# A two-layer kernel whose prelude is reordered batch by batch: LoRA mixing ahead of the layer norm's transposes

**Profile.** One profiled execution on the slowest core, in us unless ns is written; L12 is line 12 of the kernel. 1 busy time (PEld: TensorE's weight loads), 2 busy tenths in 40 slices (PEclk: granted clock), 3 DMA queues, 4 the chain that ended last, 5 costly groups with the idle time before them and its releaser, 6 DMA issues. The chain is left out here.

```text
span 2749.8 us, 41402 instructions
## 1 busy us (share of the span) xinstructions
PE 2683.6 (98%) x14090; PEld 2299.0 (84%) x14090; DVE 1761.2 (64%) x2670; ACT 1748.2 (64%) x2614; POOL 649.5 (24%) x393
## 2 busy tenths in 40 slices
PE   8999999999999999969999999999999999998999
PEld 6888888888888888857888888888888888886777
DVE  4455555555555555566777777777777777775665
ACT  2666666666666666637777787777777787772332
POOL 4433333333333333321111111110111111102331
PEclk9999999999999999989999999999999999999999
DMA  2211111111111111010000000000000000003221
GB/s 115 100 53 49 56 58 49 49 57 58 58 58 58 58 58 58 28 51 8 32 31 31 31 31 31 16 14 31 31 31 31 31 31 31 8 15 107 92 92 46
DMA packets 40064, 128.40 MB, mean 47 GB/s; under 512 B 5280, under 2 KB 5408, under 8 KB 39648
## 3 DMA queue, kind: packets, MB, share of 16 engines
q1 hardware_dynamic: 40032, 128.00, 13.4%
HBM read 125.88 MB, written 2.10 MB: 47 GB/s over the span
## 5 line engine op out<-in xcount | busy, mean ns | idle before, releaser
L47 PE MATMUL pQK<-xT_hi,w_hi 128*128 128x512 f32 x1024 | 409.2, 400 | 4.3 <-DVE xT_lo L117 2.0
L49 PE MATMUL pQK<-xT_hi,w_lo 128*128 128x512 f32 x1024 | 401.7, 392 | 0.0
L48 PE MATMUL pQK<-xT_lo,w_hi 128*128 128x512 f32 x1024 | 400.6, 391 | 0.0
L47 PE MATMUL pV<-wv_hi,xT_hi 128*128 128x256 f32 x1024 | 292.8, 286 | 0.0
L49 PE MATMUL pV<-wv_hi,xT_lo 128*128 128x256 f32 x1024 | 289.6, 283 | 0.0
L48 PE MATMUL pV<-wv_lo,xT_hi 128*128 128x256 f32 x1024 | 289.5, 283 | 0.0
L967 POOL TENSOR_TENSOR w_lo<-raw,w_hi 128x512 fp32r<-128x512 f32 x64 | 82.0, 1302 | 764.2 <-ACT w_hi L999 764.2
L507 POOL TENSOR_TENSOR sq_acc<-sq_acc,sq 128x512 f32<-128x512 f32 x64 | 82.6, 1291 | 761.1 <-ACT sq L563 761.1
L47 PEld LDWEIGHTS pQK<-xT_hi,w_hi 128*128 128x128 f32 x1024 | 193.8, 189 | 42.4 <-issue 3.1
L49 PEld LDWEIGHTS pQK<-xT_hi,w_lo 128*128 128x128 f32 x1024 | 193.5, 189 | 41.8
L627 DVE TENSOR_TENSOR pr<-pS,decay 128x512 f32<-128x512 f32 (+1 forms) x128 | 73.9, 619 | 238.7 <-PE pS L49 236.5
(11 more groups left out here) (220 smaller groups left out, 7225.4 us busy)
## 6 DMA issues: line engine op xcount, KB each, us to landing
raw<-in_w SPq DMA_DIRECT2D x32, 768.0 KB, 4.4
raw_v<-in_v SPq DMA_DIRECT2D x32, 512.0 KB, 5.3
raw_o<-in_o SPq DMA_DIRECT2D x32, 512.0 KB, 4.2
raw<-in_w SPq DMA_DIRECT2D x32, 512.0 KB, 5.8
sw<-in_sum_w SPq DMA_DIRECT2D x32, 336.0 KB, 2.9
sm<-in_sum_m SPq DMA_DIRECT2D x32, 336.0 KB, 3.4
acc<-in_fw SPq DMA_DIRECT2D x14, 512.0 KB, 3.6
acc<-in_fm SPq DMA_DIRECT2D x14, 512.0 KB, 4.5
```

Source lines behind the costliest of these rows:

```text
L47: nc.tensor.matmul(dst, a_hi, b_hi, start=first, stop=False)
L48: nc.tensor.matmul(dst, a_hi, b_lo, start=False, stop=False)
L49: return nc.tensor.matmul(dst, a_lo, b_hi, start=False, stop=last)
```

**Timings so far.**

| what | value |
|---|---|
| time, median of 3 runs (lowest, highest) | 2754.05 us (2753.82, 2757.01) |
| profiled execution, own time | 2751.62 us |
| its span | 2749.8 us |
| TensorE matmul busy | 2683.6 us (98%) |
| VectorE busy | 1761.2 us (64%) |
| ScalarE busy | 1748.2 us (64%) |
| GpSimd busy | 649.5 us (24%) |
| mean granted TensorE clock | 0.992 |
| prelude, first to last start of a TensorE matmul | 7.43 to 70.54 us |

**Reference program.**

```python
x = L0_attn_hidden_states                       # 2 x 512 x 512
xn = _layernorm(x)
x = x + _L0_attn_ref(xn, ...) + _L0_ffn_ref(xn, ...)
xn = _layernorm(x)
x = x + _L1_attn_ref(xn, ...) + _L1_ffn_ref(xn, ...)

def _L0_ffn_ref(x, gate, kernel, bias, lora_A, lora_B, lora_A_shared, lora_B_shared):
    base_out = x @ kernel + bias
    A_eff = einsum('bn,nri->bri', gate, lora_A)     # 8 groups, 16 LoRAs, rank 32
    B_eff = einsum('bn,nor->bor', gate, lora_B)
    Ax = einsum('bri,bti->btr', A_eff, x)
    delta = einsum('bor,btr->bto', B_eff, Ax)
    Ax_s = einsum('ri,bti->btr', lora_A_shared, x)
    delta = delta + einsum('or,btr->bto', lora_B_shared, Ax_s)
    return base_out + delta
```

**Patch.** The shared pair is loaded first, the second batch's tokens behind the dense kernel. On TensorE both halves of A's mixing follow the shared pair, then come the first batch's transposes, B's mixing, the first batch's projection, and the second batch's transposes between it and the first two products; the second projection follows the fourth product. The second batch's transposes go through the banks of pQK, pV and pG. VectorE and ScalarE take the second batch's layer norm between the first batch's steps. GpSimd adds the shared product to the dense kernel and splits it in four pieces, and adds the second batch's bias behind the splits for the next stage. `LayerNorm` is cut into methods for this; the layer norm between the layers keeps its order.

```diff
-        norm = LayerNorm(nc, m, sem, ph, "ln0")
+        norm = LayerNorm(nc, m, sem, ph, "ln0", [pS[:, j, :] for j in range(ST)] + [pQK[:, 0, :], pQK[:, 1, :], pV[:], pG[:]])
...
+        shared_bank = (pQK[:, 0, :], pQK[:, 1, :], pV[:], pG[:])
+        ax_bank = (pS[:, 0, :], pS[:, 2, :])
+        base_bank = [pS[:, i, :] for i in (2, 3, 0, 1, 3, 0, 1, 2)]
+
         @block.sync
         def _(sp):
-            for h in range(BATCH):
+            def tokens(h):
                 sp.dma_start(xres[:, h * ST:(h + 1) * ST, :],
                              x_in[h * SEQ:(h + 1) * SEQ, :].rearrange("(j p) n -> p j n", p=P)).then_inc(x_loaded[h], 16)
-                if h == 0:
-                    sp.dma_start(las[:], las_in).then_inc(shared_loaded, 16)
-                    sp.dma_start(lbs[:], lbs_in).then_inc(shared_loaded, 16)
-                    sp.dma_start(ident[:], ident_in).then_inc(ident_loaded, 16)
+
+            sp.dma_start(las[:], las_in).then_inc(shared_loaded, 16)
+            sp.dma_start(lbs[:], lbs_in).then_inc(shared_loaded, 16)
+            tokens(0)
             sp.dma_start(mask[:], mask_in).then_inc(mix_loaded, 16)
             sp.dma_start(gate[:], gate_in).then_inc(mix_loaded, 16)
             sp.dma_start(la, la_in).then_inc(la_loaded, 16)
+            sp.dma_start(ident[:], ident_in).then_inc(ident_loaded, 16)
             sp.dma_start(lb, lb_in).then_inc(lb_loaded, 16)
             sp.dma_start(kern[:], kern_in).then_inc(kern_loaded, 16)
-            sp.dma_start(bias0[:], bias0_in).then_inc(kern_loaded, 16)
+            tokens(1)
+            sp.dma_start(bias0[:], bias0_in).then_inc(bias_loaded, 16)
...
-            pool.wait_ge(kern_loaded, 32)
-            pool.wait_ge(shared_out, DC)
-            nc.gpsimd.tensor_tensor(kern[:], kern[:], shared[:], ALU.add).then_inc(kern_ready, 1)
+            pool.wait_ge(kern_loaded, 16)
+            for c in range(DC):
+                pool.wait_ge(shared_out, c + 1)
+                nc.gpsimd.tensor_tensor(kern[:, c, :], kern[:, c, :], shared[:, c, :], ALU.add).then_inc(kern_ready, 1)
             pool.wait_ge(k_hi, 1)
-            nc.gpsimd.tensor_tensor(kern_lo[:], kern[:], kern_hi[:].bitcast(f32), ALU.subtract).then_inc(k_lo, 1)
-            for j in range(TT):
-                pool.wait_ge(norm.xn_ready, j + 1)
-                nc.gpsimd.tensor_tensor(xres[:, j, :], xres[:, j, :], bias0[:], ALU.add).then_inc(res_ready, 1)
+            for c in range(DC):
+                nc.gpsimd.tensor_tensor(kern_lo[:, c, :], kern[:, c, :], kern_hi[:, c, :].bitcast(f32), ALU.subtract).then_inc(k_lo, 1)
+            pool.wait_ge(bias_loaded, 16)
+            for j in range(ST):
+                add_bias(j)
             split_low0(nc, m, pool, 0, 0)
             split_values_low0(nc, m, pool, 0)
+            for j in range(ST, TT):
+                add_bias(j)
...
+            for c in range(DC - 1):
+                shared_evict(c)
+            norm.deviations(act, 0)
+            shared_evict(DC - 1)
+            for c in range(2):
+                mixed_a_high(c)
+            for j in range(ST):
+                norm.high(act, j)
+            act.wait_ge(kern_ready, DC)
+            nc.scalar.activation(kern_hi[:], kern[:], ACT.Copy).then_inc(k_hi, 1)
+            norm.deviations(act, 1)
+            for c in range(2):
+                mixed_b_high(c)
+            ax_high(0)
+            for j in range(ST, TT):
+                norm.high(act, j)
...
+            ax_high(1)
...
+            dve.wait_ge(x_loaded[0], 16)
+            for j in range(ST):
+                norm.statistics(j)
+            norm.variances(dve, 0)
+            norm.scales(dve, 0)
+            norm.normalise(dve, 0)
+            norm.normalise(dve, 1)
+            mixed_a_low(0)
+            norm.normalise(dve, 2)
+            norm.low(dve, 0)
+            norm.normalise(dve, 3)
+            for j in range(1, ST):
+                norm.low(dve, j)
+            mixed_a_low(1)
+            dve.wait_ge(x_loaded[1], 16)
+            for j in range(ST, TT):
+                norm.statistics(j)
+            norm.variances(dve, 1)
+            norm.scales(dve, 1)
+            norm.normalise(dve, ST)
+            norm.normalise(dve, ST + 1)
+            for c in range(2):
+                mixed_b_low(c)
+            dve.wait_ge(sel_loaded, 16)
+            ax_split(0)
+            norm.normalise(dve, ST + 2)
+            norm.normalise(dve, ST + 3)
+            norm.low(dve, ST)
+            norm.low(dve, ST + 1)
+            add_base(0)
+            norm.low(dve, ST + 2)
+            norm.low(dve, ST + 3)
+            for j in range(1, ST):
+                add_base(j)
+            ax_split(1)
+            for j in range(ST, TT):
+                add_base(j)
...
+                pe.wait_ge(shared_out, c + 1)
...
-            pe.wait_ge(shared_loaded, 32)
-            for c in range(DC):
-                nc.tensor.matmul((pQK[:, 0, :], pQK[:, 1, :], pV[:], pG[:])[c], las[:, c * P:(c + 1) * P], lbs[:],
-                                 start=True, stop=True).then_inc(shared_done, 1)
-            pe.wait_ge(ident_loaded, 16)
-            norm.transposes(pe, 0)
-            pe.wait_ge(shared_out, DC)
-            pe.wait_ge(mix_ready, 1)
-            pe.wait_ge(la_loaded, 16)
-            mixed_a(0)
-            norm.transposes(pe, 1)
-            mixed_a(1)
-            pe.wait_ge(lb_loaded, 16)
-            for c in range(2):
...
-            pe.wait_ge(norm.xlo_done, TT)
-            pe.wait_ge(eff_lo, 2)
-            for b in range(BATCH):
...
+            def project_a(b):
...
-            pe.wait_ge(k_lo, 1)
-            pe.wait_ge(eff_lo, 4)
-            for j in range(TT):
+
+            def base(j):
...
-                if j in (2, 3):
-                    pe.wait_ge(ax_masked, (j - 1) * ST)
-                ge(pe, ffn_added, j - 3)
                 for c in range(DC):
-                    mm3(nc, pS[:, (j + 2) % 4, :], xT_hi[:, c, ts], xT_lo[:, c, ts], kern_hi[:, c, :], kern_lo[:, c, :], c == 0, False)
+                    mm3(nc, base_bank[j], xT_hi[:, c, ts], xT_lo[:, c, ts], kern_hi[:, c, :], kern_lo[:, c, :], c == 0, False)
...
+            pe.wait_ge(shared_loaded, 32)
+            for c in range(DC):
+                nc.tensor.matmul(shared_bank[c], las[:, c * P:(c + 1) * P], lbs[:], start=True, stop=True).then_inc(shared_done, 1)
+            pe.wait_ge(mix_ready, 1)
+            pe.wait_ge(la_loaded, 16)
+            mixed_a(0)
+            mixed_a(1)
+            pe.wait_ge(ident_loaded, 16)
+            for j in range(ST):
+                norm.transposes(pe, j)
+            pe.wait_ge(lb_loaded, 16)
+            mixed_b(0)
+            mixed_b(1)
+            pe.wait_ge(norm.xlo_done, ST)
+            pe.wait_ge(eff_lo, 2)
+            project_a(0)
+            norm.transposes(pe, ST)
+            norm.transposes(pe, ST + 1)
+            pe.wait_ge(k_lo, DC)
+            pe.wait_ge(eff_lo, 4)
+            base(0)
+            norm.transposes(pe, ST + 2)
+            norm.transposes(pe, ST + 3)
+            base(1)
+            pe.wait_ge(ax_masked, ST)
+            base(2)
+            base(3)
+            pe.wait_ge(norm.xlo_done, TT)
+            pe.wait_ge(ffn_added, 1)
+            project_a(1)
+            for j in range(ST, TT - 1):
+                pe.wait_ge(ffn_added, j - 2)
+                base(j)
+            pe.wait_ge(ax_masked, TT)
+            base(TT - 1)
```

More of the change, by code:

```diff
@@ L64, with __init__ @@
 class LayerNorm:
-    def __init__(self, nc, m, sem, stack, name):
-        self.nc, self.m = nc, m
+    def __init__(self, nc, m, sem, stack, name, banks):
+        self.nc, self.m, self.banks = nc, m, banks
         self.stats = stack.enter_context(nc.sbuf_tensor(name + "_stats", [P, TT, 6], f32, align_bytes=LINE))
@@ L84, in turned @@
     def turned(self, j):
[L86 to L93, removed]
-            wait_tile(j)
[L95 to L122, removed]
-        for j in range(ST):
[L124 to L134, removed]
@@ new lines, in turned, with statistics, variances @@
+        return self.banks[j].rearrange("p (c n) -> p c n", c=DC)
+    def statistics(self, j):
+        self.nc.vector.bn_stats(self.stats[:, j, :], self.m.xres[:, j, :]).then_inc(self.stats_done, 1)
+    def variances(self, dve, h):
+        for j in range(h * ST, (h + 1) * ST):
+            dve.wait_ge(self.stats_done, j + 1)
+            self.nc.vector.bn_aggr(self.mv[:, j, :], self.stats[:, j, :]).then_inc(self.mv_done, 1)
+        dve.wait_ge(self.mv_done, (h + 1) * ST)
+        var = self.mv[:, h * ST:(h + 1) * ST, 1]
+        self.nc.vector.tensor_scalar_add(var, var, LN_EPS).then_inc(self.var_ready, 1)
@@ new lines, in scales, with normalise @@
+    def scales(self, dve, h):
+        dve.wait_ge(self.std_ready, h + 1)
+        self.nc.vector.reciprocal(self.rstd[:, h * ST:(h + 1) * ST], self.std[:, h * ST:(h + 1) * ST]).then_inc(self.rstd_ready, 1)
+        dve.wait_ge(self.rstd_ready, h + 1)
```

(143 more changed lines are left out.)

**Effect.** The kernel needs nearly the same time, 0.19% less.

| what | before | after |
|---|---|---|
| median of 15 runs (lowest, highest) | 2753.46 us (2751.04, 2757.01) | 2747.74 us (2745.67, 2750.99) |
| ratio to before, 95% interval | | 0.9981 (0.9973 to 0.9989) |
| profiled execution: own time, span | 2751.62 us, 2749.8 us | 2747.60 us, 2745.8 us |
| TensorE matmul busy | 2683.6 us (98%) | 2684.1 us (98%) |
| first matmul of the linear attention | 71.98 us | 65.91 us |

The kernel became 5.7 us faster (2753.46 - 2747.74), inside the forecast's range and, by a little, within the 0.2% that the forecast held for likeliest. The interval stays clear of 1.

What follows compares the result with a forecast made beforehand. TensorE was taken to bound the kernel, prelude included. Earlier start 3.6 us plus clock 2.3 minus 0.4 given back made 5.5 us, taken as 5.0: 2749.0 us, range 2746.0 to 2752.5.

Steps and rivals of the forecast that it cites:

- the 0.2% that the forecast held for likeliest: Whole kernel: chance 0.51 of a time within 0.2% of before, against 0.45 for faster and 0.04 for slower.
- The place: Prelude up to 71.98 us: TensorE bounds it, standing still only a few tenths at a time; the number of matmuls stays.
- The start: TensorE's first matmul: with las and lbs loaded first it starts near 3.8 us instead of 7.43, 3.6 us won.
- The clock: Both batches' transposes: behind the mixing all eight tiles run at the fast pace, 5.25 us instead of 7.55, 2.3 us won.
- Given back: Second projection, right before the product needing its split: about 3.2 us to the low part against 2.8 of cover, 0.4 lost.
- VectorE, ScalarE and GpSimd should otherwise keep up.: Other engines in the prelude: beyond the 0.4 us given back, they cost TensorE nothing; no size of its own.
- The total: Sum of the terms: 3.6 + 2.3 - 0.4 = 5.5 us; 5.0 taken for a late load or later clock rise.
- The way to a slower kernel: VectorE's fixed order stops TensorE some 5 us and the clock falls: 12.5 us lost against 5.5, about 2761 us; slower: 0.04.

**Why the prediction was right, and where it was not.**

The main cause of the 5.7 us is the earlier start, kept: TensorE's first matmul came 4.29 us earlier (3.14 us instead of 7.43), since the 64 KB of lbs, a factor of the shared pair, landed 1.9 us after its issue instead of 5.6 behind 1 MB of tokens, and the reordered prelude let TensorE keep what it won. Neither the loads nor the reordering carries the gain alone. With the two loads moved ahead in the kernel before, and nothing else, the kernel took 2753.09 us, ratio 1.0001 (0.9992 to 1.0010); with the whole change but the tokens loaded first again, 2751.17 us, ratio 0.9993 (0.9984 to 1.0002).

What swallows most of the start is GpSimd. Its 4.52 us sum of the dense kernel waits for the bias load, and with the loads alone moved it began at 18.63 us, much as before (18.85), while TensorE's work had come forward. So it fell on the second batch's normalisations on VectorE: two of them took 4.61 us instead of 1.00 and TensorE stood for 2.81 us; another 1.36 us went in a wait for the first batch's tokens. Holding that sum until the normalisations were done, beside the loads, gave 2748.53 us, ratio 0.9979 (0.9970 to 0.9988): the whole change's gain (0.9981) from two small edits, without any of the reordering on TensorE.

In the whole change the sum no longer waits for the bias, and the dense kernel is loaded ahead of the second batch's tokens: it runs from 15.53 to 20.48 us, while VectorE mostly waits, and the low part meets the next normalisations (2.43 us for two) behind other TensorE work. That is read from its trace; no run moved the sum back there. Timeline of GpSimd and VectorE, of the kernel before and then of the changed one:

```profile
18.85 4.52 POOL L260 TENSOR_TENSOR kern<-kern,shared 128x2048 f32<-128x2048 f32 x1 [5.57 <-DMA bias<-in_bias]
...
19.78 0.68 DVE L95 BATCH_NORM_STATS2 ln_stats<-xres 128x6 f32<-128x512 f32 x1
...
21.37 2.03 DVE L103 TENSOR_SCALAR ln_mv<-ln_mv 128x4 f32<-128x4 f32 x1
```

```profile
15.53 4.95 POOL L261 TENSOR_TENSOR kern<-kern,shared 128x512 f32<-128x512 f32 x4 [5.53 <-DMA kern<-in_kern]
...
28.14 2.43 DVE L106 TENSOR_SCALAR ln_xn<-xres,ln_mv,ln_rstd 128x512 f32<-128x512 f32 x2
```

The Trainium skill, page "SBUF — State Buffer", section "Who interferes with whom", says that VectorE in a two-port mode, which an instruction of the normalisations' kind (`tensor_scalar`) can enter, and GpSimd share a port pair, and that the first to issue holds it for its whole instruction while the other blocks. The traces agree for that kind: with the loads alone moved the two normalisations ended at 23.89 us, 0.74 us after the sum, and with the whole change but the sum and its low part in one piece an operation of 0.17 us, started at 27.52, ended at 29.93 beside a GpSimd instruction that ended at 29.90. Not all of VectorE's work was held: within the sum of the kernel before, its statistics took 0.68 us at 19.78 and a low part read from pS 0.67 us at 20.38, as they do elsewhere.

Point by point:

- **The place.** That TensorE bounds the prelude, and that the matmuls stay the same, held: TensorE was busy for 2683.6 us before and 2684.1 us after.
- **The start.** 3.6 us were forecast, 4.29 came: right mechanism, put too small, as the estimate took the 2.6 us of a 256 KB load for the 64 KB one, and 1.9 was measured.
- **The clock.** The step that failed: 2.3 us were to come from transposes that run at the fast pace behind the mixing, 1.45 us from the first batch's (4.5 - 3.05) and 0.85 us from the second's (3.05 - 2.2; the trace has 3.02 us for the 3.05, as they start at 24.48 us and not at 24.45). The transposes did take less, by 1.48 and 1.44 us, but for the first batch the order that was credited is worth nothing: with its transposes put back ahead of the mixing the kernel took 2747.66 us, ratio 0.9979 (0.9970 to 0.9988). Those transposes then took 3.74 us at the slow pace, and the mixing behind them 6.91 us, all fast, against 9.06 in the change. The slow pace lasts until the clock rises, and whichever work stands ahead of that moment pays for it. The 1.44 us of the second batch came with tiles that were normalised ahead and stood between products: 1.58 us for four without a wait, against 3.02 with waits of 0.19 and 0.57 us.
- **Given back.** 0.4 us were to be lost ahead of the product that follows the second projection. The reader did not wait for it: the low part took 0.69 us, not the 1.24 read from the kernel before, where GpSimd's bias additions ran beside it; it ended at 53.55 and the reader started at 53.61, 0.24 us behind the matmul ahead of it. A wait of 0.34 us came in the first product instead (0.57 us between two starts that lie 0.23 apart elsewhere), where the low part took 1.81 us beside GpSimd's bias additions; from B's mixing to the linear attention 0.85 us was lost in all.
- **"VectorE, ScalarE and GpSimd should otherwise keep up."** True of the changed kernel but for that wait, and the sentence on which the sum hung without being priced: the start was added as if it paid by itself. In the old order the same start won nothing: with the loads alone moved the linear attention began at 72.01 us instead of 71.98. That the change keeps GpSimd's sum off the normalisations was in no term of the forecast: there it was lucky.
- **The total.** 5.5 us summed and 5.0 taken, 6.07 measured at the first matmul of the linear attention and 5.7 in the medians. That it came so close is in part luck: the start was put 0.7 us too small, the loss behind it 0.45 us too small, and the clock term had about the right size (2.3 us for 1.48 + 1.44 - 0.16 = 2.76 us) for a reason that did not hold. The way to a slower kernel, a stop of some 5 us at VectorE's fixed order with a fall of the clock, did not occur in the change; with the loads alone moved a shorter one did, from GpSimd's sum: 2.81 us, with the granted clock at 0.67 over the transposes behind it and the second half of the mixing at 4.04 us instead of 3.46.

What stays open is what sets the moment at which the clock rises. The first batch's transposes and both halves of A's mixing, the same work everywhere, took 13.39 us before (4.49 + 8.90), 12.07 after (3.01 + 9.06), 12.95 with the tokens loaded first (3.01 + 9.94) and 10.65 with the transposes ahead (3.74 + 6.91). So 1.3 us of the 6.07 (13.39 - 12.07) lies here, and no run tells how much of it the change brings and how much the moment. The moment alone can make nearly as much: the kernel with the loads alone moved and the one with the sum held back besides differ only in when that sum runs, and the first batch's transposes with the first half of the mixing, most of it ahead of the sum, took 8.95 us in the one trace and 7.76 in the other.

**What to carry to other kernels.**

Before counting an earlier start as won, follow it to the next engine that the bound one waits for, and look at what a third engine runs at the instant to which the work moves: here a 4.5 us GpSimd instruction that stayed where its load put it cost 3.4 of the 4.2 us won (2.43 in the wait, 1.0 in slower work behind it). A long GpSimd elementwise instruction is best placed where VectorE has nothing on the path of the kind that it holds; cutting it to pieces helped less here, since VectorE got one operation in per piece (three in 4.11 us), than holding it back (two in 1.00 us). Moving work out of a slow-clock stretch won nothing here, as other TensorE work moved in.

**What the runs showed that was not expected.**

- Even an operation on 128x4 elements can be held by GpSimd for 2.41 us (0.17 us otherwise). In the kernel before this stood in plain sight: the same operation took 2.03 us, from 21.37 to 23.40, beside a sum that ended at 23.37.
- At the start of the kernel the granted clock reads 1.00 while matmuls run at half pace: 1.78 us for a 512-column matmul of the shared pair (7.12 us for four starting at 7.43), 0.86 for one of B's mixing; and of two halves of A's mixing, the same work, the first took 5.44 us and the second 3.46, both at a granted clock of 1.00 by the profile. There the pace has to be read from durations.
- The clock can rise behind transposes as it does behind the mixing: with them put back ahead of it, the mixing ran fast from its first matmul behind 3.74 us of them; with the loads moved and the sum held back it did so too, and the last four transposes already took 0.66 us instead of 1.11. In the three other traces with the transposes first, that of the kernel before among them, the mixing began at the slow pace. The Trainium skill, page "TensorE: Matmul & The Clock Gate", section "Part 4: PE-mode transpose", says that the full clock does not engage for transposes; these two traces show otherwise, and the measurement decides here.
